# The products of the exponentials with V in two bursts a batch: a gated cross-attention and mixture-of-experts kernel

### Which function is being tuned?

```python
def _L0_xattn_ref(query, key, value, Wq, bq, Wk, bk, Wv, bv, Wo, bo):
    Q = (query @ Wq + bq).reshape(B, Sq, H, D).transpose(0, 2, 1, 3)   # H = 16, D = 16
    K = (key @ Wk + bk).reshape(B, Sk, H, D).transpose(0, 2, 1, 3)
    V = (value @ Wv + bv).reshape(B, Sk, H, D).transpose(0, 2, 1, 3)
    scores = jnp.einsum('bhqd,bhkd->bhqk', Q, K) / jnp.sqrt(jnp.float32(D))
    attn = jax.nn.softmax(scores, axis=-1)
    out = jnp.einsum('bhqk,bhkd->bhqd', attn, V)
    out = out.transpose(0, 2, 1, 3).reshape(B, Sq, E)
    return out @ Wo + bo
...
x = x + jnp.tanh(g_xattn[0]) * _L0_xattn_ref(_layernorm(x, axis=-1), ctx_1024, ctx_1024, ...)
x = x + jnp.tanh(g_ffn[0]) * _L0_ffn_ref(_layernorm(x, axis=-1), ...)
```

### What does the change do?

Six units' products with V are issued in slot 9 and six in slot 15, instead of one unit in each of the slots 4 to 15. What is computed, and the order among the units, stay.

```diff
+TIMES_V_AT = {9: 0, 15: 1}
+PER_BURST = UNITS // len(TIMES_V_AT)
...
-                    if be is not None and 4 <= i < 4 + UNITS:
-                        times_v(be, i - 4)
+                    if be is not None and i in TIMES_V_AT:
+                        for u in range(TIMES_V_AT[i] * PER_BURST, (TIMES_V_AT[i] + 1) * PER_BURST):
+                            times_v(be, u)
```

### What did one profiled run look like?

The page is one execution under the profiler, slowest core; times in us unless marked ns, Lnnn a source line. Parts: engine busy times, 40 slices in busy tenths (PEclk is TensorE's granted clock), DMA queues, the critical chain, the costliest instruction groups (busy, mean ns, idle before and its releaser), DMA issues.

```text
span 867.2 us, 24659 instructions
## 1 busy us (share of the span) xinstructions
PE 809.1 (93%) x8306; PEld 654.3 (75%) x8306; DVE 559.2 (64%) x1348; ACT 527.4 (61%) x1185; POOL 401.5 (46%) x451
## 2 busy tenths in 40 slices
PE   2689799999999999999999999998898999999997
PEld 2567577777777777777777787765697989989986
DVE  2366366576667666766676667666658678686775
ACT  3246366566666666766676666656465666666654
POOL 5444344445444544554555454501354454554643
PEclk9789799899999999999999999998799999999999
DMA  3998976677768886778687778750001101011000
GB/s 104 183 182 234 176 162 139 132 168 169 174 137 174 167 173 135 177 160 179 133 184 168 164 147 176 159 106 11 25 12 30 45 1 50 1 48 48 0 25 24
DMA packets 93617, 101.48 MB, mean 117 GB/s; under 512 B 35384, under 2 KB 86912, under 8 KB 90496
## 3 DMA queue, kind: packets, MB, share of 16 engines
q1 hardware_dynamic: 93572, 100.89, 53.3%
HBM read 71.39 MB, written 29.21 MB: 116 GB/s over the span
## 4 chain that ended last, share of the span: by engine, by line
PE 74%; DVE 13%; DMA 4%; SPq 3%; issue 3%; POOL 2%; ACT 0%; DVEq 0%; POOLq 0%
PE psum L943 14%; PE psum L956 11%; PE psum L880 10%; PE psum L1069 7%; PE psum L932 7%; PE psum L897 7%; PE psum L1055 7%; PE psum L984 3%; PE psum L914 3%; DVE negmax L681 3%; DVE probs L837 2%; DMA qs<-mrow 2%; PE psum L966 2%; PE psum L1042 1%; DVE xn L792 1%
## 5 line engine op out<-in xcount | busy, mean ns | idle before, releaser
L681 DVE TENSOR_REDUCE negmax<-psum 100x1 f32<-100x361 f32 x512 | 266.1, 531 | 175.2 <-PE psum L880 172.1
L532 ACT ACTIVATE probs<-psum 121x400 f32<-121x400 f32 x384 | 188.0, 505 | 97.2 <-PE psum L943 96.6
L880 PE MATMUL psum<-ks,qs 96*100 96x361 bf16 x512 | 163.1, 329 | 12.4 <-DMA qs<-qscr 9.1
L943 PE MATMUL psum<-qs,ks 98*121 98x100 bf16 x1536 | 160.8, 228 | 6.0 <-DMA qs<-mrow 4.5
L943 PEld LDWEIGHTS psum<-qs,ks 98*121 98x121 bf16 x1536 | 123.1, 137 | 55.0 <-issue 45.7
L488 POOL TENSOR_TENSOR sq_lo<-sq,sq_hi 128x512 fp32r<-128x512 f32 (+2 forms) x84 | 98.7, 1176 | 109.3 <-ACT sq_hi L632 109.3
L956 PE MATMUL psum<-probs,vs 120*32 120x100 f32 (+1 forms) x3072 | 141.0, 263 | 0.5 <-ACT probs L532 0.5
L837 DVE SCALAR_TENSOR_TENSOR probs<-psum,cw,probs 128x256 f32<-128x256 f32 x200 | 83.4, 476 | 56.0 <-PE psum L1069 55.3
L956 PEld LDWEIGHTS psum<-probs,vs 120*32 120x32 f32 (+1 forms) x3072 | 61.6, 109 | 60.2 <-issue 32.9
L438 POOL TENSOR_TENSOR ctx_lo<-ctx_raw,ctx_hi 128x722 fp32r<-128x722 f32 x31 | 49.6, 1601 | 122.9 <-ACT ctx_hi L515 122.9
L1069 PE MATMUL psum<-down_hi,sq_hi 128*128 128x256 f32 x300 | 85.9, 286 | 6.2 <-DVE probs L837 2.9
(11 more groups left out here) (128 smaller groups left out, 1703.5 us busy)
## 6 DMA issues: line engine op xcount, KB each, us to landing
kscr<-kp SPq DMA_DIRECT2D x32, 541.5 KB, 6.6
ks<-kscr SPq DMA_DIRECT2D x32, 541.5 KB, 6.6
ctx_raw<-in_ctx_t SPq DMA_DIRECT2D x32, 361.0 KB, 3.2
ks<-kscr SPq DMA_DIRECT2D x32, 361.0 KB, 7.6
qs<-qscr SPq DMA_DIRECT2D x192, 50.0 KB, 7.1
ks<-kscr SPq DMA_DIRECT2D x32, 180.5 KB, 8.6
qscr<-qp SPq DMA_DIRECT2D x32, 150.0 KB, 5.9
xl<-in_x SPq DMA_DIRECT2D x32, 100.0 KB
```

The lines of the kernel that those rows point to most:

```text
L532: nc.scalar.activation(probs[0:KT, i], psum[0:KT, SCORE_BANK[i % 2], 0:HPU * SQ], ACT.Exp, scale=SCALE).then_inc(exp_ready, 1)
L681: nc.vector.tensor_reduce(negmax[:, h:h + 1], psum[0:SQ, ROW_BANK[h % 2], 0:SK], axis=AX_X, op=ALU.max, negate=True).then_inc(max_ready, 1)
L880: mm(psum[0:SQ, ROW_BANK[h % 2], 0:SK], qs[0:ROWS, b.buf, h], ks[b.buf][0:ROWS, h], start=True, stop=True).then_inc(row_mm, 1)
L943: ins = mm(psum[0:KT, SCORE_BANK[u % 2], j * SQ:(j + 1) * SQ], ks[b.buf][0:MROWS, h, t * KSTEP:t * KSTEP + KT], qs[0:MROWS, b.buf, h], sta ...
```

### How fast was the old version?

| | before |
|---|---|
| time, median of 3 runs (lowest to highest) | 871.36 us (870.89 to 871.81) |
| span of the profiled execution | 867.2 us |
| busy, of the span: PE, PEld, DVE, ACT, POOL | 93%, 75%, 64%, 61%, 46% |
| 400 to 500 us: PE, DVE, ACT, POOL busy | 99.14, 66.42, 66.59, 49.28 us |
| 400 to 500 us: granted clock, DMA share | 1.00, 0.77 |
| times V (L956): first and last start | 60.4 and 614.6 us |

### What happened to the run time?

Change in run time: -4.0%.

The changed kernel takes 835.5 us (833.45 to 837.26, 4 runs) against 871.12 us for the kernel before (867.77 to 871.81, now 4 runs); the ratio is 0.960, with an interval of 0.957 to 0.963. The profiled execution spans 835.5 us (before: 867.2 us).

A forecast was written before the change was run, and what follows sets the result against it. TensorE was taken to bound the kernel. Merges save 2.5 us a batch, waits return about 0.7 and 0.6 us; 1.2 us remains, 32 times, 38 us, less about 1 us in the last batch: 834 us, range 814 to 853.

The forecast's parts named there:

- The main cause: Around the times-V units on TensorE: entering and leaving the narrow 32-column products costs 0.28 us each time.
- What bounds the stretch: Between 200 and 500 us TensorE is busy 99% of the time at full granted clock; other engines wait for it.
- The sum on TensorE: Eleven groups of units become two; nine merges at 0.28 us take 2.5 us off a batch of 17.2 us.
- What is given back: Waiting in bare slots, slots 5 to 9 and the bursts leaves 1.2 us a batch of the saving.
- 0.7 us a batch of waiting: Bare slots 10 to 14 and 4 take 0.5 us each, not 0.37 us, returning about 0.7 us.
- 0.6 us for the slots before the first burst and the bursts: Scores in slots 5 to 9 wait for queued exponentials; both engines run dry in the bursts: together 0.6 us.
- the 1 us for the last batch: In the last batch products no longer hide behind the exponentials, which takes about 1 us off the gain.
- the forecast's factor of 32: The gain of 1.2 us a batch was counted 32 times, 38 us.
- The way to the other side: Bursts starve VectorE and ScalarE, TensorE waits in bare slots, its clock falls; batch grows 0.4 us: 884 us; slower 0.08.

### Why was the prediction right?

The forecast was 834 us, from 871 us; measured were 835.5 us, or 835.5 - 871.1 = -35.6 us. The main cause is that the products with V form two groups a batch instead of eleven: TensorE makes nine passages fewer from its wide products (96 to 128 columns of weights) to the 32-column ones and back, and each such passage costs it 0.26 to 0.28 us. Step by step:

**What bounds the stretch: right, but for one wait.** The forecast started from TensorE being busy 99% of the time in the attention phase of the kernel before, with nothing to wait for. With lighter reductions and exponentials on the other two engines that kernel took 866.1 us against 867.1 us, so a saving on TensorE could reach the end. One wait was there all the same: at the end of each step the transposition of the row maxima stood behind only two units (a unit is four heads by one key tile) and waited for VectorE's last reduction. With the shorter reductions the wait of its weight load fell from 12.2 to 5.2 us. In the changed kernel six units stand in front of it and hide it. That is about 7 us of the gain, by estimate, which the forecast had in no term and which comes from where the units stand.

**The main cause: right, and now measured.** The forecast read the price of stepping from the wide products to the 32-column products and back as 0.28 us, from what a lone unit added to a slot (0.45 us) and what a second one added to the first (0.17 us). With one wide matmul put between each two of the burst's units, the burst took 2.74 us; with the same five matmuls behind it, 1.44 us: 0.26 us a passage, and 69.4 us in the whole kernel (917.8 against 848.4 us). With a matmul of 32 columns in between instead, alike in all else, a unit followed the last after 0.22 us instead of 0.49 us, and the kernel took 839.1 us. So the gain came from nine passages fewer a batch; where the products stand added the 7 us above and, on balance, took more than that back as waiting. The trace shows what goes with the price: on both sides of a passage the weight load starts together with its own matmul, and on leaving the 32-column products the weight loads stood idle for 0.15 us. Between products of 32 columns the loads were made 0.09 and 0.12 us ahead. The Trainium skill, in "TensorEngine Tiling (Array Packing)", section Key Properties, says that changing the tiling mode drains TensorE; the 0.26 us agree with that in kind. That the passage is such a change of mode is inferred from the width alone.

**The sum on TensorE: right in size.** Nine merges of such groups at 0.28 us made 2.5 us a batch, or 81 us over 32 batches; at the 0.26 us measured between the extra matmuls they make 2.3 us, or 75 us. The 0.17 us for a further unit came out too: two units and the way out of them take 0.48 us where hardly anything waits, six take 1.18 us, so four more take 0.70 us. The forecast let less than half of the sum arrive, and 35.6 us did.

**What is given back: about right in size, a little too small.** After the change units are multiplied only in slots 9 and 15 of a step's 16, so the slots 10 to 14 and 4 are left bare. The forecast took 0.7 us a batch of waiting for these, and 0.6 us for the slots before the first burst and the bursts. In one steady step of the changed kernel the gaps on TensorE are 0.22 and 0.39 us among the bare slots 10 to 14, and 0.21 and 0.35 us in slots 5 and 6, together 1.17 us. By the whole time it is more: 75 to 81 us of merges and the 7 us of the hidden wait, less the 35.6 us that arrived, leave about 1.5 us a batch, by estimate. So the forecast's time came out as close as it did partly by luck: what it left out on either side, about 0.2 us a batch each, cancelled.

When the reductions fell from 530 to 291 ns and the exponentials from 504 to 337 ns, the burst kernel gained 17.8 us (0.55 us a batch), the kernel before no clear amount: so about half of the 1.17 us was waiting for these two engines. The other half is seen in the trace (the exponential that stands behind ScalarE's two copies of K, and the load of the transposed maxima), but no run removed it. Before that run 0.8 to 1.1 us a batch had been expected to come back, which was too much. Six bursts of two, which leave no long bare stretch, kept TensorE 99% busy and took 839.9 us: five merges brought 28.6 us, and four more only 4 to 7 us, hardly clear of the scatter.

**What the forecast left out.** The wait for the load of the transposed maxima rose from 4.5 to 9.3 us. The load itself landed 2.2 us after it was issued, instead of 1.7 us; that the DMA engines have less time in a shorter batch (their share went from 0.77 to 0.84) is the likely reason, but no run tested it. It is small beside the rest, but it was in no term; and the 1 us for the last batch was not measured by itself. The gain is also not even over the batches, as the forecast's factor of 32 took it to be: in the two profiles the 21 steps from the eleventh transposes of x to the 32nd took 361.6 us before and 337.8 us after, 1.14 us a step less, but the ten steps ahead of them (the last seven with products with V) 182.6 and 181.5 us. These ten are irregular in every profile, and what holds them up was not tested.

**The way to the other side did not come.** It wanted a lower granted clock in the gaps. Between 200 and 500 us the clock stayed at 1.00 (2.4 GHz), and its mean over the span went from 0.967 to 0.965.

### What carries over to other kernels?

Where products of few weight columns alternate with wide ones on TensorE, measure the distance between starts with and without the narrow product in the slot: the passage, not the product, may be what costs (here 0.26 of 0.45 us), and running the narrow ones back to back saves one passage per merge. Group them only as far as TensorE stays the bound: here six groups of two brought 28.6 us and two groups of six 35.6 us, and each merge beyond leaves a stretch in which the other engines set the pace. What is then left shows up as waits of TensorE that were not there before, and the list of those is the list of what to shorten next. Read the waits of the weight loads as well as those of the matmuls: the one wait that the change hid stood only there.

### What did the runs show that was not expected?

A matmul of another type, other rows and other operands between two 32-column units costs no more than a little time of its own if its weights are 32 columns wide too: 0.22 us from unit to unit, against about 0.17 us in an uninterrupted burst. The difference, 0.05 us, is what a wide matmul of as many moving columns takes when five stand together (0.27 / 5). And shortening the reductions and exponentials did not simply free what they had held: the wait for a small load (`qs<-mrow`, 3.1 KB) went from 9.3 to 15.5 us as the two operations shrank.
